# Mixture-of-experts layer on one core: gathers one tile further ahead, the ranks of the tokens earlier, constant matmuls in TensorE's waits

**Profile.** The page is one execution under the profiler, slowest core; times in us unless marked ns, Lnnn a source line. Parts: engine busy times, 40 slices in busy tenths (PEclk is TensorE's granted clock), DMA queues, the critical chain, the costliest instruction groups (busy, mean ns, idle before and its releaser), DMA issues.

```text
span 528.6 us, 14275 instructions
## 1 busy us (share of the span) xinstructions
PE 490.0 (93%) x4510; PEld 425.3 (80%) x4511; DVE 375.7 (71%) x719; ACT 297.0 (56%) x608; POOL 226.3 (43%) x274
## 2 busy tenths in 40 slices
PE   7988983799999799999999999999999999993997
PEld 6555662688888688888888888889999999992886
DVE  4568986467867678876868769765668787864564
ACT  2342542576544764648555486344687878781663
POOL 4500007334637547275472764645555445221121
PEclk8798995899999899999999999999999999997899
DMA  6302734525535655356553553344456445134973
GB/s 231 141 1 88 245 138 143 174 61 171 177 110 164 188 167 179 114 170 189 169 172 113 178 183 91 92 115 113 126 149 175 138 147 147 52 112 141 409 292 133
DMA packets 75811, 80.61 MB, mean 152 GB/s; under 512 B 42983, under 2 KB 61740, under 8 KB 74732
## 3 DMA queue, kind: packets, MB, share of 16 engines
q1 hardware_dynamic: 58240, 43.67, 26.3%
q0 software_dynamic: 7936, 22.29, 12.9%
q10 hardware_dynamic: 9580, 13.94, 8.4%
HBM read 53.40 MB, written 26.48 MB: 151 GB/s over the span
## 4 chain that ended last, share of the span: by engine, by line
PE 53%; DMA 16%; issue 10%; DVE 8%; POOL 7%; SPq 1%; ACT 1%; ACTq 1%; DVEq 0%; POOLq 0%
PE bank L1365 10%; DMA gq<-rows_by_slot 7%; PE bank L1378 7%; PE bank L1216 6%; PE bank L1421 5%; DMA region<-z_by_token,src 5%; POOL region L569 4%; PE bank L1351 4%; PE bank L1353 4%; PE bank L1352 4%; POOL y_by_choice L577 3%; DMA rows_by_slot<-region 3%; PE bank L1327 2%; PE bank L1328 2%; PE bank L1329 2%
## 5 line engine op out<-in xcount | busy, mean ns | idle before, releaser
L721 ACT ACTIVATE region<-bank,b1p,cbits 128x256 f32<-128x256 f32 (+1 forms) x368 | 163.8, 521 | 125.7 <-PE bank L1329 53.1
L577 POOL DMA_INDIRECT y_by_choice<-region,dst x71 | 88.5, 1247 | 163.7 <-DVE region L1072 153.0
L1378 PE MATMUL bank<-w2s,region 128*128 x1200 | 135.1, 273 | 0.0
L1378 PEld LDWEIGHTS bank<-w2s,region 128*128 128x128 f16 x1200 | 117.1, 98 | 14.2 <-issue 0.7
L1103 DVE TENSOR_TENSOR region<-region 128x512 f16<-128x512 f32 (+1 forms) x184 | 103.7, 573 | 29.2 <-ACT region L708 24.8
L1327 PE MATMUL bank<-region,w1s 128*128 128x256 f16 x400 | 111.8, 279 | 8.0 <-DVE region L1109 5.7
L1328 PE MATMUL bank<-region,w1s 128*128 128x256 f16 x400 | 111.7, 279 | 0.0
L1329 PE MATMUL bank<-region,w1s 128*128 128x256 f16 x400 | 111.7, 279 | 0.0
L569 POOL DMA_INDIRECT region<-z_by_token,src x71 | 76.4, 1076 | 82.1 <-DVE src L1045 59.2
L1099 DVE CAST region<-region 128x512 f16<-128x512 f32 x100 | 44.8, 448 | 43.7 <-ACT region L721 43.2
L1109 DVE STREAM_TRANSPOSE region<-gq 128x1024 f16<-128x1024 f16 (+1 forms) x44 | 43.4, 986 | 23.5 <-DMA gq<-rows_by_slot 23.5
(11 more groups left out here) (253 smaller groups left out, 626.3 us busy)
## 6 DMA issues: line engine op xcount, KB each, us to landing
region<-in_L_ffn_W ACTq DMA_DIRECT2D x12, 1024.0 KB, 6.1
rows_by_slot<-region SPq DMA_DIRECT2D x33, 256.0 KB, 2.1
gq<-rows_by_slot SPq DMA_DIRECT2D x132, 64.0 KB
w1s<-y_by_choice SPq DMA_DIRECT2D x12, 512.0 KB, 9.7
w1s<-in_x SPq DMA_DIRECT2D x8, 512.0 KB, 8.6
z_by_token<-w1s SPq DMA_DIRECT2D x16, 256.0 KB, 2.3
region<-in_L_ffn_W SPq DMA_DIRECT2D x4, 1024.0 KB, 7.6
region<-in_x SPq DMA_DIRECT2D x8, 256.0 KB, 4.0
```

What stands on the lines that cost most here:

```text
L577: g.indirect_dma_start(out=ybuf, out_offset=bass.IndirectOffsetOnAxis(ap=at, axis=0), in_=ysb[:, a % 2, h, :], in_offset=None).then_inc(s_ ...
L721: m = s.activation(midf[:, b, c * n:(c + 1) * n], FB[b][:, c * n:(c + 1) * n], ACT.Relu, bias=b1p[:, bass.ds(r, 1), f:f + 1].rearrange("p ...
L1378: last = mm(YB[par][:, h * D:(h + 1) * D], mids[:, par, l, b, c * TS + h * P:c * TS + (h + 1) * P], w2_at(e, w, f), start=(f == 0 and l == ...
```

**Old kernel.**

| what | value |
|---|---|
| time, median of 3 runs (lowest to highest) | 530.41 us (529.58 to 531.2) |
| profiled execution: time, span | 530.51 us, 528.6 us |
| mean granted TensorE clock | 0.958 |
| busy: TensorE, VectorE, ScalarE, GpSimd | 490.0, 375.7, 297.0, 226.3 us |
| TensorE's clock and busy time, 77 to 85 us | 0.70, 1.40 of 8.00 us |
| the same, 85 to 91 us | 0.50, 3.03 of 6.00 us |
| the same, 91 to 97 us | 0.76, 3.10 of 6.00 us |
| the same, 310 to 365 us | 1.00, 55.00 of 55.00 us |
| the same, 480 to 489 us | 0.67, 1.05 of 9.00 us |
| TensorE waits for the first rows (L1403), for tile 1's rows (L1306) | 7.3 us, 2.9 us |
| TensorE waits for turned rows (L1327 on VectorE's L1109) | 5.7 us, in 4 waits |

**Task.**

```python
def reference(x, q_right, gate, W_in, ..., W_out, b_out):      # x: (8, 512, 256)
    r = cond(x, ...)             # rotation of the channels, one 256x256 matrix here
    t = (r @ W_in + b_in).reshape(4096, 256)
    logits = t @ W_gate + b_gate                # 8 experts
    topv, topi = top_k(softmax(logits), 2)
    topv = topv / topv.sum(-1)
    mid = relu(einsum('nd,edh->neh', t, W1) + b1)        # 1024 wide
    eout = einsum('neh,ehd->ned', mid, W2) + b2
    moe = sum of the two chosen experts, weighted by topv
    return x + moe @ W_out + b_out
```

**Patch.** It does seven things. GpSimd issues the gathers of tile a+3 where it issued those of a+2, so they stand in front of the scatter of tile a-1 and of the one behind it; the gather waits for the store of the tile that used the buffer. The first expert's table is made on VectorE and not on GpSimd. The product that spreads the largest x stands ahead of the second z pair, and the product of the ranks behind that pair and not behind the third. VectorE works out the scale of z behind the choices and not in the midst of them, and the exponents and the low parts of the first z pairs come after the order of the experts. The exponents of the experts are picked ahead of the last two low parts. Two of the four low parts of the first expert's weights are made behind the first table. TensorE multiplies constants: six more at the start, 52, 6 and 8 around the transposes of the first rows, and 74 behind the last unit.

```diff
@@ -281,7 +281,7 @@
         s_sx = sem("z_scale_ready")
         s_zlo = sem("z_split")
         s_ho = sem("exponents_ready")
-        s_tab = sem("tables_ready")
+        s_tab, s_tab0 = sem("tables_ready"), sem("first_table_ready")
         s_rte = sem("shares_ready")
 
         s_g = [sem(f"rows_gathered{i}") for i in range(2)]
@@ -582,17 +582,16 @@
             gather(0)
             gather(1)
             pool.wait_ge(s_ho, 1)
-            table(0)
             for a in range(NTILE):
-                if a + 2 < NTILE:
-                    if a == 0:
-                        pool.wait_ge(s_r0p, 1)
-                    else:
-                        if a == 1:
+                for t in (2, 3) if a == 0 else (a + 3,):
+                    if t < NTILE:
+                        if t == 2:
+                            pool.wait_ge(s_r0p, 1)
+                        elif t == 3:
                             pool.wait_ge(s_xp, 1)
                         else:
-                            pool.wait_ge(s_bw[a % 2], 16 * (a // 2))
-                    gather(a + 2)
+                            pool.wait_ge(s_bw[t % 2], 16 * (t // 2 - 1))
+                        gather(t)
                 if a < NBIG and phase(a) == 2 and rank_of(a) + 1 < E:
                     table(rank_of(a) + 1)
                 if a:
@@ -710,8 +709,10 @@
             def step(v):
                 r = act.value_load(tile_e[0:1, v:v + 1], min_val=0, max_val=E - 1)
                 n, j = cols(v), rank_of(v)
-                if v < NBIG and (v == 0 or phase(v) == 0 and rank_of(v) > 0):
-                    act.wait_ge(s_tab, j + 1)
+                if v == 0:
+                    act.wait_ge(s_tab0, 1)
+                if v < NBIG and phase(v) == 0 and rank_of(v) > 0:
+                    act.wait_ge(s_tab, j)
                 for b in range(4):
                     act.wait_ge(s_mp, v * 4 + (b + 1))
                     if v:
@@ -940,8 +941,6 @@
                 link(v.scalar_tensor_tensor(t3[:, t], dl[:, t], 0.0, ie, ALU.is_equal, ALU.mult))
                 link(v.tensor_reduce(mx[:, 1, t], t3[:, t], AX.X, ALU.min))
                 link(v.tensor_tensor(oh[:, 0, t], ie, wide(1), ALU.is_equal))
-                if g == 1:
-                    z_scale()
                 dve.wait_ge(s_exp, g + 1)
                 link(v.scalar_tensor_tensor(pr[:, t], oh[:, 0, t], -2.0, ex[:, t], ALU.mult, ALU.add))
                 link(v.tensor_reduce(mx[:, 2, t], pr[:, t], AX.X, ALU.max))
@@ -960,8 +959,7 @@
                                     ).then_inc(s_xmx, 1)
 
             E8 = [P, E, E]
-            exponents()
-            z_low(0)
+            z_scale()
             dve.wait_ge(s_rank, 1)
             rk = TB[0][:].rearrange("p (s e t) -> p s e t", s=2, e=E)
             link(v.tensor_tensor_scan(incl[:].rearrange("p e t -> p (e t)"), scan_keep[:].rearrange("p e t -> p (e t)"),
@@ -975,8 +973,9 @@
             link(v.tensor_tensor(etmp[:], pick[:], bc(iota_row[:, 0:E].unsqueeze(1), E8), ALU.mult))
             link(v.tensor_reduce(cnt[:, 2, :], etmp[:], AX.X, ALU.add))
             v.tensor_copy(order_i[:], cnt[:, 2, :]).then_inc(s_ord, 1)
-            z_low(1)
-            z_low(2)
+            exponents()
+            for i in range(3):
+                z_low(i)
             v.tensor_tensor(sv[:], incl[:], rk[:, 0], ALU.add)
             count = incl[:, :, NT - 1]
             link(v.tensor_copy(cnti[:, 0, :], count))
@@ -1027,9 +1026,11 @@
                     z_low(9)
                 dve.wait_ge(s_oh, k + 1)
 
-            for i in range(12, 15):
-                z_low(i)
+            z_low(12)
+            z_low(13)
             powers(0, TB[1][:, 0:2])
+            expert_exponents()
+            z_low(14)
             z_low(15)
 
             dve.wait_ge(s_ohp, K)
@@ -1045,10 +1046,27 @@
             v.tensor_scalar(src[:, 1, :], src[:, 0, :], K.bit_length() - 1, None,
                             ALU.logical_shift_right).then_inc(s_idx, 1)
 
-            expert_exponents()
             tile_ranks()
-            for i in range(4):
-                piece(0, i)
+            piece(0, 0)
+            piece(0, 1)
+
+            def first_table():
+
+                e = dve.value_load(order_i[0:1, 0:1], min_val=0, max_val=E - 1)
+                hx = hf[:, 0:1]
+                u, low, k2, k3, k4, k5 = (kk[:, i, 0:1] for i in range(6))
+                link(v.tensor_copy(h12[:, 0, :], hw[:, 0, :]))
+                link(v.tensor_scalar(u, h12[:, 0, 0:1], hx, None, ALU.add))
+                link(v.tensor_scalar(low, u, hbr[:, 1, 0:1], 0.0, ALU.subtract, ALU.max))
+                link(v.tensor_scalar(k2, low, hbr[:, 2, 0:1], -1.0, ALU.subtract, ALU.mult))
+                v.tensor_scalar(k3, h12[:, 0, 0:1], k2, hzf[:, 1:2], ALU.add, ALU.add)
+                v.tensor_scalar(k4, h12[:, 0, 1:2], k2, 127.0 - 77.0, ALU.subtract, ALU.add)
+                link(v.tensor_scalar(k5, k2, 127.0, None, ALU.add))
+                link(v.tensor_scalar(cbits[:, :, 0, 0:1], kk[:, 3:6, 0:1], 1.0, 254.0, ALU.max, ALU.min))
+                link(v.tensor_scalar(cbits[:, :, 1, 0:1], cbits[:, :, 0, 0:1], float(1 << 23), None, ALU.mult))
+                v.tensor_tensor(b1p[:, 0, :], bT[:, 0:E * KF].rearrange("p (e c) -> p e c", e=E)[
+                    :, bass.ds(e, 1), :].rearrange("p e c -> p (e c)"),
+                    cbits[:, 2, 1, 0:1].bitcast(f32).to_broadcast([P, KF]), ALU.mult).then_inc(s_tab0, 1)
 
             def shares():
                 link(v.tensor_scalar(mx[:, 3, :], mx[:, 2, :], 1.0, None, ALU.add))
@@ -1128,7 +1146,9 @@
             dve.wait_ge(s_r0p, 1)
             v.tensor_copy(xsr[:, 0, KD:2 * KD].rearrange("p m t -> p (m t)"), XB[1][:].bitcast(f16)[:, 0:KD * TS]
                           ).then_inc(s_r0l, 1)
-            dve.wait_ge(s_tab, 1)
+            first_table()
+            piece(0, 2)
+            piece(0, 3)
             dve.wait_ge(s_late, 16 * 2)
             for a in range(NSTEP):
                 step(a)
@@ -1171,7 +1191,7 @@
             mm, tr = nc.tensor.matmul, nc.tensor.transpose
             NR = E * KF + KD
             pe.wait_ge(s_id, 1)
-            for i in range(12):
+            for i in range(18):
                 mm(bank[5][:, 0:P], ident[:], ident[:], start=True, stop=True)
             pe.wait_ge(s_brow, 16 * 2)
             tr(bank[7][:, 0:NR], brow[:], ident[0:NR, 0:NR]).then_inc(s_btp, 1)
@@ -1275,19 +1295,18 @@
             logits_t(1)
             pe.wait_ge(s_b3, 1)
             z_pair(0)
-            z_pair(1)
             pe.wait_ge(s_xm2, 1)
             pe.wait_ge(s_bsq, 1)
             pe.wait_ge(s_wsq, 1)
             mm(bank[5][:, 256:256 + E + 2], ones[:], bss[:], start=True, stop=True)
             mm(bank[5][:, 192:193], ones[0:1, :], xtop[:], start=True, stop=True).then_inc(s_xm3, 1)
+            z_pair(1)
+            pe.wait_ge(s_m, LG)
+            m_et = m16[:].rearrange("p e t -> p (e t)")
+            mm(TB[0][:, 0:E * NT], before[:], m_et, start=True, stop=True)
+            mm(TB[0][:, E * NT:2 * E * NT], ones16[:], m_et, start=True, stop=True).then_inc(s_rank, 1)
             for i in range(2, NP):
                 z_pair(i)
-                if i == 2:
-                    pe.wait_ge(s_m, LG)
-                    m_et = m16[:].rearrange("p e t -> p (e t)")
-                    mm(TB[0][:, 0:E * NT], before[:], m_et, start=True, stop=True)
-                    mm(TB[0][:, E * NT:2 * E * NT], ones16[:], m_et, start=True, stop=True).then_inc(s_rank, 1)
                 if i == 13:
                     norms(0, TB[1][:, 0:2])
                     rows_of_slots(0)
@@ -1396,12 +1415,21 @@
                         pe.wait_ge(s_wl, g * 4 + 4)
                     second_layer(a - 1, 1 - par, last)
 
+            def spin(b, n):
+                for _ in range(n):
+                    mm(b[:, 0:2 * P], ones16[:], iota16[:].rearrange("p c q -> p (c q)"), start=True, stop=True)
+
+            pe.wait_ge(s_zlo, 14)
+            spin(ZB[3], 52)
             for h in range(H):
                 pe.wait_ge(s_f[h], 16)
                 for m in range(2 * KD):
                     at = m % KD * TS + h * P
                     last = tr(XB[m // KD][:].bitcast(f16)[:, at:at + P], gxv[:, 0, h, :, m], ident16[:])
+                if h < H - 1:
+                    spin(ZB[3], 6)
             last.then_inc(s_r0p, 1)
+            spin(ZB[3], 8)
             pe.wait_ge(s_te, 1)
             tiles(pe, tile)
             for v in range(NBIG, NSTEP):
@@ -1411,6 +1439,8 @@
                 else:
                     second_unit(v - 1, expert(v - 1))
             second_unit(NSTEP - 1, expert(NSTEP - 1))
+            pe.wait_ge(s_mf, 4 * NSTEP)
+            spin(bank[6], 74)
 
             def project(i, par):
                 pe.wait_ge(s_zt, i + 1)
```

**Outcome.** Run time went down by 4.1%.

The changed kernel took 508.54 us (median of 4 runs, 508.13 to 511.08) where the kernel before took 530.81 (529.58 to 531.46): a ratio of 0.9593, 95% interval 0.9556 to 0.963. It is faster by about 22 us; 13 were forecast, and 508.5 us lies under the range of 511 to 524. The profiled execution took 508.8 us, its span is 507.0 us.

A forecast was written before the change was run, and what follows sets the result against it. Three stretches were taken to bound the kernel: TensorE's stop for the choices, the big tiles' late turned rows, and the end's first projection. 3 + 8 + 2 = 13 us, 530.4 to 517.4 us, range 511.0 to 524.0.

The forecast's parts named there:

- Gathers: Big tiles, first 19 second layers: 9.0 us lost, gathers a tile earlier give rows some 10 us more; 8 us back.
- Choices and ranks: Front part: without z's scale in their midst choices end about 40.5 us, later work moves up by TensorE's idling; 3 us.
- End: First projection takes 3.18 us where the next takes 1.73; constants holding the clock return about 2 us with its transposes.
- The start: TensorE's stretch up to the first z pair: in no term of the prediction.
- The first tile: First tile: nothing counted, as TensorE waits for tile 1's rows anyway and a fast first half only lengthens that wait.
- The way to slower that the prediction named: Big tiles: early gather holds the scatter, VectorE then TensorE stall about 1 us a tile over 19; 544 us, slower 0.03.

**Why the prediction was right in direction and too small.**

The measured gain is 22 us (21.6 of the span in the profiled executions). Its largest single part, 8.2 us in the profile, comes from the gathers that GpSimd now issues ahead of an older tile's scatter; the part that the prediction lacked is TensorE's clock at the start (3.9 us) and the first tile (4.5 us), 8.4 us together.

**Gathers, forecast 8 us back of 9.0 lost: right.** From tile 1's second layer to tile 19's the profile of the kernel before has 197.9 us and that of the changed kernel 189.6. With the gathers' place as the only edit, on top of 18 constant matmuls at the start, the same stretch is 189.64 us, TensorE is busy in all of it, and the median falls from 526.55 to 515.58 us. Undone in the changed kernel, it costs 10.5 us in that stretch, and the time is 520.70 us. That it costs more there fits a loop of scatter, gather, store and reading back that sets when rows come, so that what the first tiles gain is waited for again. By the medians the term is worth 11 to 12 us; no profile shows where the 2 to 3 us beyond the stretch lie.

**Choices and ranks, forecast 3 us: the mechanism right, the size too large, the total near by luck.** The prediction said that the later work moves up by what TensorE idles for the choices, and took 3 us; that stop is 1.87 us in the profile of the kernel before. From the first z pair to the slot map, whose last operation on VectorE releases the gathers, 3.6 us were gained. The old order put back in the changed kernel costs 1.9 of them; the other 1.6 is TensorE's clock, which was 0.89 behind the stop in the kernel before and 1.00 in the changed one. The prediction counted no clock there, and six other profiles with the old order, all with 18 constant matmuls, do not have the low one.

**End, forecast 2 us: right.** Without the 74 constant matmuls the first projection takes 3.38 us, and the end 1.6 us more. The table of milestones shows only 1.1 us, because the second pair's rows landed late in the changed kernel (6.79 us for that load).

**The start, not counted at all: the first step that failed.** The prediction began with the choices and took what stands ahead of them as given, although the diff had six more matmuls there. In the kernel before the granted clock from 10 to 25 us was 0.73, a mix of 1.2 and 2.4 GHz; in the changed kernel it was 1.00, so the first z pair came at 31.43 us and not 35.37. The clock before fell twice: behind a wait of 2.18 us for the bias rows (0.62 from 8.6 to 13 us, 1.8 us lost) and from 18 to 25 us (0.55, 2.2 us lost). The six matmuls fill most of that wait, and none of 14 profiles with 18 has the first fall. Two of them have the second (first z pair at 33.7 and 34.1 us), and a profile of the changed kernel with 12 has neither, so it is a matter of odds, and that the six prevent the second fall is not shown. Added alone to the kernel before, they take the median from 530.58 to 526.55 us (1.3 to 5.3 us by the interval); 22 made nothing better (509.45 us). The Trainium skill, TensorE: Matmul & The Clock Gate, Part 1, says that the default state is throttled and activity releases it, and that how many matmuls run slow varies from run to run. The second agrees with these rows; the first is borne out by the fall behind the wait only, as the profile has a clock of 1.00 from the first constant matmul on.

**The first tile, counted as nothing: the second step that failed.** The prediction said that TensorE waits for tile 1's rows anyway. It took the time of those rows as fixed, and that time moved: TensorE turned them 15.96 us behind the slot map before and 12.3 after, without a wait, and from the slot map to tile 1's second layer it is 36.6 us before and 32.1 after. The reason is an order of transfers. In the kernel before one gather took 4.73 us on GpSimd while VectorE made four low parts of the weights (83.30 to 88.15 us); the next gather then went out behind two loads of the second expert's weights. With those loads held back in the kernel before with 18 matmuls, TensorE's wait for tile 1's rows (3.3 us) was gone. In the changed kernel the exponents moved out of the way, so the slow gather is the second one; that holds back the loads too, and all gathers go out ahead of them.

Of the 4.5 us, 3.7 are gained up to the turning of tile 1's rows. Behind it the clock gives 1.5: in the kernel before 15 more products of tile 0 started 0.21 us apart, where the changed kernel has 0.11. A wait of 0.75 us for tile 2's turned rows takes half of that back. By single edits, the exponents moved alone gave 1.1 us and two low parts moved back cost 1.8. The table put back on GpSimd, and the constants in the middle taken out, changed the distance by 0.3 us each, no more than profiles alike in this part differ by (32.1 to 32.6 us). The remaining 1.6 us is not shown to belong to one edit; 0.7 of it is also in the kernel before with 18 matmuls (35.9 us).

These gains are not free-standing. With the weight load held back and the old place of the gathers, tile 0 finished 3.8 us sooner and the time stayed at 526.74 us; with the gathers ahead as well it was 516.71, since TensorE then waited 2.5 us for tile 2's rows. No single move gave more than 1.1 us at tile 1; the 4.5 us are seen only where low parts, loads and gathers moved together.

The way to slower that the prediction named, a gather that waits for a store and holds the scatter behind it, did not come about: TensorE was busy for the whole of 150 to 310 us.

**What to carry to other kernels.**

A change that lists only small moves in front of a stretch must be followed to the transfers that those moves release: here 0.6 us of work moved on VectorE decided which gather was the slow one, and with it whether a gather or 2 MB of weights went out first. A wait on rows is not a constant of the kernel, so a faster first half is not to be called worthless because a wait follows it; ask what sets that wait's end and whether the diff touches it. Look at the granted clock in the first stretch before anything else, since constants there are the cheapest part of a change, and measure them with enough runs and several profiles, because a fall of the clock in one profile can be chance.

**What the runs showed of the hardware that was not expected.**

An indirect gather's issue on GpSimd took 0.95 us alone, 2.85 us under two of VectorE's operations with two inputs in memory (128x1024, f32 and f16) and 4.73 or 5.26 us under four; each time it ended about 0.8 us behind the last of them (88.99 us behind 88.15). The Trainium skill, GPSIMD Engine Reference, Key points, says that GpSimd shares its SBUF interfaces with VectorE and contends with instructions in a 2-port mode or with two SBUF inputs; the trace agrees, and shows a full stop where the page says contention: the gather of 4.73 us took about as long as the 0.95 us of an undisturbed one and the 3.89 us for which the low parts still ran behind its start.

TensorE's clock at the start was not settled by the program alone. Kernels with the same 12 or 18 matmuls had their first z pair between 31.4 and 35.4 us in different executions. Two of them, the kernel before with 18 matmuls and the same with the gathers moved, have the same work for TensorE up to there and the same waits of 0.34 and 0.78 us from 17 to 20 us; the one had a clock of 1.00 from 18 to 25 us, the other 0.52.
